# Third stage of a two-layer decoder kernel: probabilities transposed as pairs of 64-row tiles, eight heads at a time, with a new engine order

### Which function is being tuned?

```python
x = x + _L0_xattn_ref(_layernorm(x), ctx, ctx, ...)
x = x + _L0_ffn_ref(_layernorm(x), ...)
x = x + _L1_xattn_ref(_layernorm(x), ctx, ctx, mask, ...)   # 16 heads of 64
x = x + _L1_ffn_ref(_layernorm(x), rhs)                     # int8

def _L1_xattn_ref(q, k, v, attn_mask, ...):
    hq, hk, hv = q @ Wq, k @ Wk, v @ Wv                      # per head
    attn = einsum('bidn,bjdn->bijn', hq, hk) + relative terms
    attn = softmax(where(attn_mask, -INF, attn / sqrt(128)), axis=2)
    out = einsum('bijn,bjdn->bidn', attn, hv) * sigmoid(q @ head_w)
    out = out @ Wo + residual
    return layernorm(out) * ln_g + ln_b
```

### What was edited?

The transposes of the probabilities are made for eight heads in one go, each in two halves of 64 query rows: rows 0 to 63 go to one PSUM bank, rows 64 to 127 to another, alternating. ScalarE copies the two banks into interleaved places of one tile `probT`, which replaces a ring of two. The orders on TensorE, ScalarE, VectorE and GpSimd are new, and so are the PSUM banks of nearly every product of the stage. The int8 product and the output of a sequence come one step later, so the stage has one more step, and the loop starts at step 10.

```diff
-LOOPS = ((6, 12), (4, NB - 4), (8, NB - 4))
+LOOPS = ((6, 12), (4, NB - 4), (10, NB - 4))
...
-        probT = ring("probT", [SK, HG * S])
+        probT = sb("probT", [SK, 2 * HG * S])
...
-            peeled(layer1, LOOPS[2][1], NB + 6)
+            peeled(layer1, LOOPS[2][1], NB + 7)
...
+        def query_half(a, half_):
+            return heads(a, 2 * HG)[:, :, half_ * S // 2:(half_ + 1) * S // 2]
...
 # ScalarE (the same again for the second eight heads, banks 2 and 3)
-                    act.wait_ge(A1["probT_ps"], 4 * t + 1)
-                    act.activation(probT[0][:, :], PS[0:SK, 1, :], ACT.Copy).then_inc(A1["probT0"], 1)
...
+                    act.wait_ge(A1["probT_ps"], 2 * t + 1)
+                    act.activation(query_half(probT, 1), heads(PS[0:SK, 0, :], 2 * HG), ACT.Copy)\
+                        .then_inc(A1["probT1"], 1)
+                    act.activation(query_half(probT, 0), heads(PS[0:SK, 5, :], 2 * HG), ACT.Copy)\
+                        .then_inc(A1["probT0"], 1)
...
 # TensorE
-                def probs_transpose(p, g, bank):
-                    for q in range(HG):
-                        last = pe.transpose(PS[0:SK, bank, q * S:(q + 1) * S], cols(prob[p], g * HG + q, SK),
-                                            ident_sb[:, :])
-                    return last
+                def probs_transpose(p, g, banks):
+                    for q in range(2 * HG):
+                        for half_, bank in enumerate(banks):
+                            rows = slice(half_ * S // 2, (half_ + 1) * S // 2)
+                            last = pe.transpose(PS[0:SK, bank, q * S // 2:(q + 1) * S // 2],
+                                                cols(prob[p], g * HG + q, SK)[rows], ident_sb[rows, rows])
+                    return last
...
+                    pe.wait_ge(A1["scaled0"], ready)
+                    pe.wait_ge(A1["scaled1"], ready)
+                    probs_transpose(p, 0, (5, 0)).then_inc(A1["probT_ps"], 1)
...
+                    pe.wait_ge(A1["probT0"], t + 1)
+                    freed(pe, (A1["relw0"], t + 4, t + 3), (A1["probT1"], t + 1, t))
                     for q in range(HG):
                         n, m = head_at(1 * HG + q), 2 + q // 2
                         last = mm(PS[(q % 2) * DK:(q % 2 + 1) * DK, 0, (m % 4) * S:(m % 4 + 1) * S], cols(hv[p], n, DK),
-                                  probT[1][:, q * S:(q + 1) * S])
+                                  cols(probT, 1 * HG + q, S))
                     last.then_inc(A1["av"], 1)
+                    for q in range(HG):
+                        n, m = head_at(0 * HG + q), 0 + q // 2
+                        last = mm(PS[(q % 2) * DK:(q % 2 + 1) * DK, 0, (m % 4) * S:(m % 4 + 1) * S], cols(hv[p], n, DK),
+                                  cols(probT, 0 * HG + q, S))
+                    last.then_inc(A1["av"], 1)
```

More of the change, by code:

```diff
@@ L71, in decoder_kernel @@
         relr = ring("relr", [S, H * SK])
-        probT0 = probT + [r[0:SK, 0:HG * S] for r in relr]
+        probT0 = [probT[:, 0:HG * S], probT[:, HG * S:2 * HG * S]] + [r[0:SK, 0:HG * S] for r in relr]
         kT = ring("kT", [D, NPAIR * SK])
@@ L396, in layer1 @@
                     pool.tensor_tensor(fin[p][:, :], xt, fin[p][:, :], ALU.add).then_inc(F1["out"], 1)
+                t, p = s + 2, par
+                if on(t):
+                    pool.wait_ge(A1["var"], t + 1)
+                    pool.tensor_tensor(rstd[p][:, 0:1], ve[p][:, 0:1], mhalf[:, :], ALU.pow).then_inc(A1["rstd"], 1)
+                t, p = s - 5, 1 - par
+                if on(t):
+                    pool.wait_ge(F1["var"], t + 1)
+                    pool.tensor_tensor(rstd3[p][:, :], ve3[p][:, :], mhalf[:, :], ALU.pow).then_inc(F1["rstd"], 1)
+                t, p = s - 4, par
+                if on(t):
+                    pool.wait_ge(A1["ovar"], t + 1)
+                    pool.tensor_tensor(rstd2[p][:, :], ve2[p][:, :], mhalf[:, :], ALU.pow).then_inc(A1["orstd"], 1)
+                t, p = s - 2, par
+                if on(t):
+                    pool.wait_ge(A1["rsum"], 4 * t + 1)
+                    scale_probs(p, 0).then_inc(A1["scaled0"], 1)
+                    pool.wait_ge(A1["rsum"], 4 * t + 2)
+                    scale_probs(p, 1).then_inc(A1["scaled1"], 1)
+                t, p = s - 3, 1 - par
+                if on(t):
+                    xt = x_all[:, bass.ds(t, 1), :].rearrange("p a d -> p (a d)")
+                    pool.tensor_tensor(xb[p][:, :], xt, b_sb[:, :], ALU.add).then_inc(A1["xb"], 1)
             run_steps(pool, attn0, ffn0, layer1)
@@ L492, in exp_heads @@
                     return last
+                t, p = s, par
+                if on(t):
+                    if isinstance(t, int) and t < 2:
+                        act.wait_ge(F0["up_ps"], NB)
+                    act.wait_ge(A1["xnT_ps"], t + 1)
+                    act.activation(xnT[p][:, :], PS[:, 0, S:2 * S], ACT.Copy).then_inc(A1["xnT"], 1)
+                t, p = s - 7, 1 - par
+                if on(t):
+                    act.wait_ge(F1["acc_ps"], t + 1)
+                    after(act, F1[f"stored{p}"], loads(t - 2, p))
+                    act.activation(fin[p][:, :], PS[:, 4, 384:384 + D], ACT.Copy, scale=tiny[p][:, 2:3]).then_inc(F1["deq"], 1)
+                t, p = s - 3, 1 - par
+                if on(t):
+                    exp_heads(prob[p], nmax[p], ssum[p], 14, 2).then_inc(A1["probs"], 1)
+                t, p = s - 1, 1 - par
+                if on(t):
+                    act.wait_ge(A1["rel_ps"], 4 * t + 4)
+                    act.activation(relw[p][:, 10 * WIN:12 * WIN], PS[:, 6, 0:2 * WIN], ACT.Copy)
+                    act.activation(relw[p][:, 14 * WIN:16 * WIN], PS[:, 5, 0:2 * WIN], ACT.Copy)\
+                        .then_inc(A1["relw3"], 1)
+                t, p = s - 4, par
+                if on(t):
+                    act.wait_ge(A1["av"], 4 * t + 4)
+                    act.activation(cols(oT1, 1, 512), PS[:, 2, :], ACT.Copy).then_inc(A1["oT1"], 1)
+                t, p = s - 3, 1 - par
+                if on(t):
+                    exp_heads(prob[p], nmax[p], ssum[p], 10, 2).then_inc(A1["probs"], 1)
                 t, p = s - 2, par
@@ L554, in layer1 @@
                     act.activation(cols(oT1, 0, 512), PS[:, 0, :], ACT.Copy).then_inc(A1["oT0"], 1)
+                t, p = s, par
+                if on(t):
+                    act.wait_ge(A1["rel_ps"], 4 * t + 3)
+                    act.activation(relw[p][:, 8 * WIN:10 * WIN], PS[:, 5, 0:2 * WIN], ACT.Copy)
+                    act.activation(relw[p][:, 12 * WIN:14 * WIN], PS[:, 4, 0:2 * WIN], ACT.Copy)\
+                        .then_inc(A1["relw2"], 1)
+                t, p = s - 3, 1 - par
+                if on(t):
+                    act.wait_ge(A1["probT_ps"], 2 * t + 2)
+                    act.activation(query_half(probT, 0), heads(PS[0:SK, 2, :], 2 * HG), ACT.Copy)\
+                        .then_inc(A1["probT2"], 1)
+                    act.activation(query_half(probT, 1), heads(PS[0:SK, 3, :], 2 * HG), ACT.Copy)\
+                        .then_inc(A1["probT3"], 1)
                 t, p = s - 2, par
@@ L557, in layer1 @@
                     act.wait_ge(A1["nmax"], 4 * t + 3)
+                    exp_heads(prob[p], nmax[p], ssum[p], 12, 2)
+                    act.wait_ge(A1["nmax"], 4 * t + 4)
                     exp_heads(prob[p], nmax[p], ssum[p], 8, 2)
[L559 to L584, removed]
@@ L803, in layer1 @@
             def layer1(s, par):
+                t, p = s - 5, 1 - par
+                if on(t):
+                    dve.wait_ge(A1["orstd"], t + 1)
+                    dve.tensor_scalar(uo[p][:, :], uo[p][:, :], mv2[p][:, 0:1], rstd2[p][:, :], ALU.subtract, ALU.mult)\
+                       .then_inc(A1["onorm"], 1)
+                t, p = s - 6, par
+                if on(t):
+                    dve.wait_ge(F1["inv"], t + 1)
+                    dve.tensor_scalar(qx[p][:, :], xf[p][:, :], tiny[p][:, 1:2], MAGIC, ALU.mult, ALU.add).then_inc(F1["round"], 1)
+                    dve.wait_ge(F1["round"], t + 1)
+                    dve.tensor_scalar(xf[p][:, :], qx[p][:, :], MAGIC, 127.0, ALU.subtract, ALU.min).then_inc(F1["clip"], 1)
+                    dve.wait_ge(F1["clip"], t + 1)
+                    dve.tensor_scalar(qxi[p][:, :], xf[p][:, :], -127.0, None, ALU.max).then_inc(F1["q"], 1)
+                t, p = s + 2, par
+                if on(t):
+                    if isinstance(t, int):
+                        dve.wait_ge(F0["x_done"], NB if t > 3 else t + 1)
+                    norm_stats(A1, t, p)
                 t, p = s - 1, 1 - par
                 if on(t):
-                    dve.wait_ge(A1["hk_ps"], 2 * t + 1)
-                    dve.tensor_copy(cols(kT[p], 1, 4 * SK), PS[:, 6, 0:4 * SK]).then_inc(A1["kT1"], 1)
+                    dve.wait_ge(A1["hk_ps"], 2 * t + 2)
```

(183 more changed lines are left out.)

317 lines of the change are left out of this document (85 added, 232 removed), and 7 rows, old and new, of the table A1.

### Where does the old version spend its time?

The page is one execution under the profiler, slowest core; times in us unless marked ns, Lnnn a source line. Parts: engine busy times, 40 slices in busy tenths (PEclk is TensorE's granted clock), DMA queues, the critical chain, the costliest instruction groups (busy, mean ns, idle before and its releaser), DMA issues.

```text
span 467.8 us, 15917 instructions
## 1 busy us (share of the span) xinstructions
PE 444.8 (95%) x5635; PEld 333.3 (71%) x5635; DVE 397.4 (85%) x1316; ACT 372.8 (80%) x1467; POOL 256.9 (55%) x370
## 2 busy tenths in 40 slices
PE   8999999999779989899999999999999999999981
PEld 7556666666547777677888788788788788788760
DVE  5899988899568966698889988988989989988974
ACT  1999898898925565698898888888888888889971
POOL 2678878788936640024434544544643643645694
PEclk9999999999989999999999999999999999999997
DMA  7150000000000004896646656556566566466200
GB/s 224 39 188 22 13 7 11 11 7 8 1 1 0 1 1 108 220 211 161 147 112 151 148 115 159 139 117 157 135 140 155 114 159 150 109 159 147 47 8 22
DMA packets 54383, 44.74 MB, mean 96 GB/s; under 512 B 43952, under 2 KB 49328, under 8 KB 54320
## 3 DMA queue, kind: packets, MB, share of 16 engines
q1 hardware_dynamic: 53616, 43.59, 38.3%
q10 hardware_dynamic: 704, 0.32, 0.3%
HBM read 22.92 MB, written 20.97 MB: 94 GB/s over the span
## 4 chain that ended last, share of the span: by engine, by line
PE 85%; ACT 6%; DVE 4%; POOL 2%; issue 1%; SPq 1%; DMA 1%; POOLq 0%; DVEq 0%; ACTq 0%
PE PS L981 70%; PE PS L995 6%; PE PS L1160 6%; ACT prob L490 2%; PE PS L1142 1%; ACT prob L417 1%; DMA mask<-in_mask 1%; PE PS L1284 1%; POOL prob L303 1%; SPq L232 1%; PE PS L1244 0%; PE PS L1132 0%; PE PS L1021 0%; ACT fin L584 0%; SPq L240 0%
## 5 line engine op out<-in xcount | busy, mean ns | idle before, releaser
L349 POOL TENSOR_TENSOR prob<-prob,rsum 128x480 f32<-128x480 f32 x64 | 63.1, 987 | 108.1 <-DVE rsum L863 58.2
L490 ACT ACTIVATE prob<-prob,nmax 128x120 f32<-128x120 f32 x256 | 98.6, 395 | 2.4 <-DVE nmax L955 2.3
L417 ACT ACTIVATE prob<-PS,nmax 128x120 f32<-128x120 f32 x256 | 88.8, 412 | 0.1
L303 POOL TENSOR_TENSOR prob<-prob,rsum 128x480 f32<-128x480 f32 x64 | 62.6, 991 | 19.9 <-DVE rsum L696 12.7
L417 ACT ACTIVATION_READ_ACCUMULATOR prob<-PS,nmax 128x1 f32 x256 | 65.8, 260 | 0.0
L490 ACT ACTIVATION_READ_ACCUMULATOR prob<-prob,nmax 128x1 f32 x256 | 51.5, 201 | 0.0
L981 PE MATMUL PS<-rT,qv 64*32 64x152 f32 x2048 | 47.6, 295 | 1.5 <-DVE prob L836 0.9
L995 PEld LDWEIGHTS PS<-ident,prob 128*120 128x120 f32 x256 | 27.8, 137 | 25.9 <-issue 14.1
L981 PE MATMUL PS<-xnT,wq 128*128 128x128 f32 x288 | 43.2, 286 | 0.4 <-ACT xnT L565 0.4
L981 PEld LDWEIGHTS PS<-ctx,wk 128*128 128x128 f32 x288 | 37.1, 192 | 7.7 <-issue 6.5
L981 PE MATMUL PS<-wv,ctx 128*120 128x512 f32 (+1 forms) x96 | 40.4, 502 | 0.1
(11 more groups left out here) (195 smaller groups left out, 1117.8 us busy)
## 6 DMA issues: line engine op xcount, KB each, us to landing
rel_scratch<-relw SPq DMA_DIRECT2D x128, 152.0 KB, 2.7
relr<-rel_scratch SPq DMA_DIRECT2D x64, 240.0 KB, 4.2
ctx<-in_ctxT SPq DMA_DIRECT2D x32, 60.0 KB, 1.9
out_x<-fin SPq DMA_DIRECT2D x16, 64.0 KB, 1.6
x_all<-in_x SPq DMA_DIRECT2D x1, 640.0 KB, 6.7
wr<-in_wr SPq DMA_DIRECT2D x1, 512.0 KB, 4.9
wq<-in_wq SPq DMA_DIRECT2D x1, 512.0 KB, 3.7
wk<-in_wk SPq DMA_DIRECT2D x1, 512.0 KB, 4.5
```

The lines of the kernel that those rows point to most:

```text
L303: return pool.tensor_tensor(pr, pr, cols(rsum[p], g, HG).unsqueeze(2).to_broadcast([S, HG, SK]), ALU.mult)
L349: return pool.tensor_tensor(pr, pr, cols(rsum[p], g, HG).unsqueeze(2).to_broadcast([S, HG, SK]), ALU.mult)
L417: last = act.activation(cols(prob[p], n, SK), cols(scores, q, SK), ACT.Exp, bias=nmax[p][:, n:n + 1], accum_out=ssum[p][:, n:n + 1])
L490: last = act.activation(cols(pr, n, SK), cols(pr, n, SK), ACT.Exp, bias=bias[:, n:n + 1], accum_out=total[:, n:n + 1])
```

### How long did it take before?

| What | Value |
|---|---|
| median of 3 runs | 470.91 us (470.51 to 471.17) |
| the profiled execution, its time and its span | 469.63 us, 467.8 us |
| PE, weight load (PEld), DVE, ACT, POOL busy in the span | 444.8, 333.3, 397.4, 372.8, 256.9 us |
| the chain that ended last | 85% PE, 6% ACT, 4% DVE, 2% POOL |
| third stage, 260 to 420 us: PE busy in every 20 us | 20.00 us |
| the end, 440 to 468 us: PE, DVE, ACT busy | 15.13, 18.07, 14.77 us |
| granted TensorE clock, mean | 0.989 |

### Did it help?

The kernel now needs 1.6% less time.

The kernel took 463.73 us (median of 4 runs, 462.50 to 466.10) against 470.71 us before (median of 4, 469.69 to 471.17). The ratio is 0.984, with a 95% interval of 0.981 to 0.987: 7.0 us faster.

The account below looks back on a forecast made before the run. TensorE was taken to bound the third stage. Of 0.75 us saved per step 0.6 was counted, 9 us over some 15 full steps, less perhaps 1 us for the extra step: 463 us, range 455 to 470.

Parts of the forecast that it names:

- TensorE bounds the stage: Middle of the third stage: TensorE busy for all of 20.00 us, so shortening its work shortens the 17.22 us step.
- the next limit: Third-stage step: VectorE, busy 18.59 of 20 us, stops the shortening at its 16.0 us per step.
- Two halves run side by side: Third-stage transposes: 64 columns streamed instead of 128, in two row halves; eight heads cost 0.6 us instead of 0.88.
- entering the tiled form: Paired transposes: some 0.2 us added to half of 0.88, giving 0.6 us for eight heads.
- The rival: Paired transposes: weight loads set the pace, 1.09 us against 0.88, some 477 us in all; chance of slower 0.14.
- The step's gain: Third-stage step: about 0.3 us saved twice plus about 0.2, together 0.75; 0.6 counted for order misfits and VectorE.
- four times 0.44: Transposes before: four cost 0.44 us, so eight cost 0.88; the new form saves about 0.3 us twice per step.
- Two products with the values side by side: Products with the values: one group of 1.09 us against two of 0.66, about 0.2 us saved per step.
- The cost at the end: End of the third stage: the extra step, holding only the last sequence's int8 product, takes back perhaps 1 us.
- The total: Whole kernel: 0.6 us over some 15 full steps is 9 us, less perhaps 1, leaving 463 us; chance of faster 0.78.

### Why was the prediction right, and where its sum was off?

**The cause.** The kernel is faster because the transposes of a step cost TensorE 1.14 us instead of 1.90, which took most of the 0.90 us off a step of 17.22. They do so because they run as alternating row halves, each group with other work on parts of the array on one side. With whole transposes in the new order the kernel took 1.0072 of the time before, with paired halves in the old order 1.0115, and with both together 0.984. As tried here, neither part gains alone. In the new order the form shortens a step from 16.93 to 16.32 us, and the order by itself from 17.22 to 16.93.

**TensorE bounds the stage: right.** It was busy for 20.00 of 20 us before and after, and the step fell with its work, from 17.22 to 16.32 us. VectorE, named as the next limit, had 18.22 of 20 us after and did not stop it.

**Two halves run side by side, 0.6 us for eight heads: right.** They cost 0.52 and 0.62 us, against 0.92 and 0.97 for whole ones in the same order. With the same records sorted by half, a group went back to 0.91 us and the step to 16.89. (Sorting also ends the alternation between two PSUM banks; that the halves and not the banks matter is argued and not tested: the products with the values, in two column halves that write one bank, are as fast per column.) The 0.2 us that the forecast set for entering the tiled form came from no row; over half of a whole group's 0.92 and 0.97 us the pairs cost 0.16 and 0.04 us. The page "TensorEngine Tiling (Array Packing)" of the Trainium skill says under "Key Properties" that different tiles can load weights and multiply in parallel; the sorted run agrees, since without neighbours in different halves the gain is gone. The rival, weight loads that set the pace at 1.09 us a group, did not come about.

**The step's gain was sized too small: 0.75 us summed and 0.6 counted, 0.90 measured.** The transposes lost 0.76 us, since the old ones took 1.90 us per step and not four times 0.44. Two products with the values side by side gave 0.15 us (2.20 to 2.05) instead of 0.2: the forecast compared the lengths of the groups (twice 0.66 against 1.09), and not the distances between starts (twice 0.59 against 1.02).

**The cost at the end was sized too small and put on the wrong work: 1 us forecast for one more step with the last int8 product, 3.4 measured.** The extra step cost nothing: from the last output product to the end of the span it is 13.8 us before and 13.9 after. The loss lies ahead of it, from the last sequence's product with the head weights (433.62 us before, 423.08 after) to that output product: 20.4 us before, 23.8 after. Rows of the timeline of PE there, of the kernel before and then after:

```profile
453.98 2.05 PE L981 MATMUL PS<-wo,oT_pairs 128*128 128x128 f32 x16
```

```profile
436.64 1.09 PE L973 MATMUL PS<-probT,hv 120*64 120x128 f32 x16 [1.23 <-ACT probT L599]
...
446.84 2.05 PE L973 MATMUL PS<-wo,oT_pairs 128*128 128x128 f32 x16
```

TensorE waits 4.7 us in all there instead of 2.2. Three of the waits, of 1.02, 1.23 and 1.01 us, are for the copies of eight heads' transposes; before there was one such wait, of 0.41. ScalarE, which makes the copies, is full for some 15 us in both drains. The granted clock adds to it; rows of busy times and granted clock (after PE, PEld, DVE, ACT and POOL), before and then after:

```profile
440.00:445.00 5.00, 4.31 (x39) 3.17 (x37) 4.90 (x14) 5.00 (x22) 3.40 (x5) 1.00 0.04 13
```

```profile
435.00:440.00 5.00, 2.76 (x25) 2.21 (x25) 4.72 (x17) 5.00 (x20) 4.17 (x7) 0.92 0.04 13
440.00:445.00 5.00, 4.80 (x59) 4.10 (x58) 2.90 (x17) 2.78 (x9) 4.53 (x10) 0.74 0.02 7
```

After, TensorE was busy for only 2.76 of 5 us, and then its granted clock was 0.74, where it was 1.00 all through the drain before: two output products and the pairs between them took 4.22 us (438.56 to 442.78), some 1.6 more than at a granted clock of 1.00, an estimate. The clock is not needed for a loss: with whole transposes in the new order and with the halves sorted it stayed at 1.00 there, with waits of 1.0 to 1.2 us for the same copies, and the stretch took 23.6 and 23.3 us (a part of that is their longer transposes). With the pairs alone in the old order, without an extra step, the end took 3.2 us longer than before. All of these make the transposes of eight heads in one go; that this is the reason is argued and not tried, and the exact shares stay open.

**The total: met partly by luck.** 0.6 us times 15 less 1 is 8 us; measured were 11.8 us between the first and the last sequence (0.79 per step over all 15) less 3.4 at the end and 1.25 at the start. The two errors nearly cancel. Of the 1.25 us, 1.16 were there before the third stage began, where the two kernels do the same work and the granted clock differed (0.94 against 1.00 from 140 to 160 us), so no run shows them to be a cost of the change. Taking away the 1.36 us wait for a load at the start changed nothing (463.16 us): another wait, of 1.55 us, stood in its place.

**What the forecast did not see: the order is a condition of the gain.** It took the saving as one of the new form and the order as something that would cost a part of it. With the pairs alone, in the old order, the step grew to 17.57 us. Around one group the neighbours on the full array each grew by about 0.10 us (0.89 to 0.99, 0.86 to 0.96), so that one group gained 0.06 us in place of 0.26, and copies that came later cost 0.54 us; without these the step would be some 17.0 us, an estimate, so in the old order most of the gain was lost to the neighbours and the rest to the copies. With the two groups moved by one place in the new kernel, between full products, the step grew to 17.07 us, about 0.5 of the 0.75 us at the neighbours. The page "TensorEngine Tiling (Array Packing)" of the Trainium skill says under "Key Properties" that changing the tiling mode drains TensorE; the longer neighbours agree, and no run here isolates a drain.

### What carries over to other kernels?

Row halves of a transpose or product paid here only when neighbours alternated between the halves, and in full only ahead of other work in the same halves: read what the neighbours of a group cost, not just the group. When a form and an order change together, run each alone, since here both alone were slower and only the two together were faster. And price the start and the drain of a pipeline apart from its steps; here the drain, where TensorE waits for ScalarE, took back 3.4 of 11.8 us.

### What did the runs show of the hardware?

Going from the full array to parts of it and back has a price that no idle time shows: about 0.10 us in each full neighbour. A group of pairs adds 0.52 us when the content product, in halves of the same size, follows it, and 0.62 when a full product or the relative scores, on smaller parts, follow. The kernel before shows the price without any pairs: a query product adds 0.99 us behind the content product (341.91 to 342.90) and 0.89 with work on the full array on both sides (352.93 to 353.82).

After short waits at the start of the stage the granted clock fell in some runs. In the run with whole transposes in the new order TensorE was busy for 3.33 us from 190 to 195 us and was then granted 0.66 from 195 to 200, and its key product took 1.94 us instead of 1.15. In the profiled run of the kernel after it was busy for 3.50 us from 190 to 195 and stayed at 1.00. Granted clock and time also move from run to run of one and the same kernel: 15 later runs of the kernel before lay between 469.49 us (mean granted clock 0.989) and 473.82 us (0.984). So 1 us between two single traces need not be a difference of the kernels.
